# Stage beginnings reordered, and the feed-forward's first rows and first chunk made in the last two blocks of the local attention

## What was changed

- Projection: six blocks of x are loaded ahead instead of two, four of them into buffers of later stages; the start values of the later stages' semaphores are set in eight portions, one after each step, instead of all after the first moments; ScalarE makes a group's high part before the middle part of the group before, and copies V in place of VectorE; the next rows are normalised at a step's beginning.
- Causal attention: the semaphores' start values are set by ScalarE and VectorE instead of VectorE alone; the shift of the first group is made before the early maxima of the second group; GpSimd scales the rotary tables for the first layer in four parts there.
- Local attention: it reads the tables already scaled; the squares, the split of `wo` and the second block's rotation stand elsewhere in the first blocks' order; the feed-forward's loads start at the sixth block from the end instead of the fourth, its moments, normalised rows, transposes, conversion and split are made one to two blocks earlier, and a new function makes its first chunk's products in the last block, in PSUM that both stages share.
- Feed-forward: chunk 0 of step 0 is no longer made there; `w2` is split earlier; the tables of the next layer are loaded and scaled in it.

```diff
@@ -133,7 +135,8 @@
             sp.dma_start(wst[:, :, 512:768], wv.rearrange("(k p) n -> p k n", p=P)).then_inc(w_loaded, 16)
-            sp.dma_start(xin[:, 1], x_t[1]).then_inc(x_loaded[1], 16)
+            for i in range(1, AHEAD):
+                sp.dma_start(blocks[i], x_t[i]).then_inc(x_loaded[i], 16)
             sp.dma_start(K.base[:, :, :, :], K.tables).then_inc(K.zeroed, 16)
...
@@ -168,8 +171,8 @@
                 store_xn(s, j, s // 2)
-                if s + 2 < SUPERS:
-                    sp.dma_start(xin[:, j], x_t[s + 2]).then_inc(x_loaded[j], 16)
+                if s + AHEAD < SUPERS:
+                    sp.dma_start(blocks[s], x_t[s + AHEAD]).then_inc(x_loaded[s], 16)
...
@@ -207,6 +210,8 @@
                         rstd_of(s + 2, j)
+                for t, n in K.starts[s::SUPERS]:
+                    pool.sem_inc(t, n)
...
@@ -235,8 +240,6 @@
                 causal_presets()
-                for t, n in K.starts:
-                    pool.sem_inc(t, n)
...
@@ -249,17 +252,30 @@
+            def high(s, g):
+                act.wait_ge(q_ready, ONE + s * CG + g + 1)
+                act.wait_ge(part_stored[g], ONE + s * 16)
+                act.activation(parts[:, g, 0], pQ[:, g], ACT.Copy).then_inc(part0, 1)
+            def middle(s, g):
+                act.wait_ge(rest_ready, ONE + CG + s * CG + g + 1)
+                act.activation(parts[:, g, 1], rest[:, g], ACT.Copy).then_inc(part1, 1)
             def step(s, j, it, final):
                 for g in range(CG):
-                    u = s * CG + g
-                    act.wait_ge(q_ready, ONE + u + 1)
-                    act.wait_ge(part_stored[g], ONE + s * 16)
-                    act.activation(parts[:, g, 0], pQ[:, g], ACT.Copy).then_inc(part0, 1)
-                    act.wait_ge(rest_ready, ONE + CG + u + 1)
-                    act.activation(parts[:, g, 1], rest[:, g], ACT.Copy).then_inc(part1, 1)
+                    high(s, g)
+                    if g:
+                        middle(s, g - 1)
                     if g == CG - 2 and not final:
                         hi_of(s + 1, 1 - j)
+                middle(s, CG - 1)
+                for v in range(2):
+                    act.wait_ge(v_ready, ONE + s * 2 + v + 1)
+                    if v == 0:
+                        act.wait_ge(v_stored[j], ONE + it * 16)
+                    act.activation(vst[:, j, :, 2 * v:2 * v + 2],
+                                   pV[:, v].rearrange("p n (g c) -> p g n c", g=CG), ACT.Copy).then_inc(v_copied, 1)
...
@@ -299,9 +315,9 @@
             def step(s, j, it, final):
+                if not final:
+                    normalise(s + 1, 1 - j, it + j)
                 for g in range(CG):
-                    if g == 1 and not final:
-                        normalise(s + 1, 1 - j, it + j)
                     u = s * CG + g
...
@@ -310,12 +326,6 @@
                         lo_of(s + 1, 1 - j)
-                for v in range(2):
-                    dve.wait_ge(v_ready, ONE + s * 2 + v + 1)
-                    if v == 0:
-                        dve.wait_ge(v_stored[j], ONE + it * 16)
-                    dve.tensor_copy(vst[:, j, :, 2 * v:2 * v + 2],
-                                    pV[:, v].rearrange("p n (g c) -> p g n c", g=CG)).then_inc(v_copied, 1)
...
@@ -481,6 +494,8 @@
                         split_qkv(pool, W, 0, n - SPLIT_AT)
+                    elif i == len(DIAGONAL) // 2 and 0 <= n - TABLE_AT < TPB // 2:
+                        scale_tables(pool, K, W, 0, scales, n - TABLE_AT)
                     for pair in range(2):
...
@@ -518,7 +533,8 @@
                 load_qkv(sp, W, 0, wqkv)
-                place_shift(0, NJ + NEARLY + 1)
+                load_scales(sp, W, 0, scales, qk_scales)
+                place_shift(0, NJ + 1)
...
@@ -606,10 +622,10 @@
                     maxima(idx, 0, 0, (idx, 0))
+                turn_shift(0, (NJ, 0))
                 load_wait(1, 0)
                 for idx in range(NEARLY):
-                    maxima(idx, 1, 1, (NJ + idx, 0))
-                turn_shift(0, (NJ + NEARLY, 0))
+                    maxima(idx, 1, 1, (NJ + 1 + idx, 0))
...
@@ -669,13 +685,14 @@
+            start_at_one(act, [t for t in mine if t not in by_dve])
             act.sem_inc(p_ready, 2)
...
         def _(dve):
-            start_at_one(dve, mine)
+            start_at_one(dve, by_dve)
             def take_max(idx, job):
...
@@ -720,9 +737,9 @@
                 split(0, NJ)
+                take_shift((NJ, 0))
                 for idx in range(NEARLY):
-                    take_max(idx, (NJ + idx, 0))
-                take_shift((NJ + NEARLY, 0))
+                    take_max(idx, (NJ + 1 + idx, 0))
...
@@ -758,6 +775,20 @@
+def load_scales(sp, W, layer, scales, qk_scales):
+    sp.dma_start(scales[:, :, :], qk_scales[layer][None].broadcast_to([P, 4, LD])).then_inc(W.sems["scales_loaded"], 16)
+def scale_tables(pool, K, W, layer, scales, part):
+    if part == 0:
+        pool.wait_ge(W.sems["scales_loaded"], ONE + (layer + 1) * 16)
+    rows = K.base[:, 2 * part:2 * part + 2].rearrange("p t f d -> p t (f d)")
+    by = scales[:, :, :].rearrange("p f d -> p (f d)")[:, None, :].broadcast_to([P, 2, 4 * LD])
+    pool.tensor_tensor(rows, rows, by, ALU.mult).then_inc(W.sems["tab_ready"], 1)
 def load_qkv(sp, W, layer, wqkv):
...
@@ -871,6 +906,11 @@
                 sp.sem_inc(K.passed, 1)
+                for i in range(2):
+                    sp.wait_ge(S["x1_stored"][i], ONE + (layer * (NW // 2) + SUP) * 16)
+                sp.sem_inc(K.passed, 1)
+                for i in range(2):
+                    load_h(sp, F, layer, X, i, i)
                 feed_constants()
...
@@ -878,14 +918,8 @@
                           .then_inc(F.sems["w1_loaded"], 16)
-                for i in range(2):
-                    sp.wait_ge(S["x1_stored"][i], ONE + (layer * (NW // 2) + SUP) * 16)
-                sp.sem_inc(K.passed, 1)
-                for i in range(2):
-                    load_h(sp, F, layer, X, i, i)
             def step(w, j, it):
-                if w == NW - 4:
+                if w == NW - 6:
                     start_feed()
...
@@ -933,12 +967,8 @@
-            pool.wait_ge(S["w_loaded"], ONE + (layer + 1) * 2 * 16)
-            pool.tensor_tensor(tab[:, :].rearrange("p t f d -> p t (f d)"), base[:, :].rearrange("p t f d -> p t (f d)"),
-                               scales[:, :, :].rearrange("p f d -> p (f d)")[:, None, :]
-                               .broadcast_to([P, TPB, 4 * LD]), ALU.mult).then_inc(S["tab_ready"], 1)
-            pool.wait_ge(S["tab_ready"], ONE + layer + 1)
             inverse_norm(0, 0, 0)
+            pool.wait_ge(S["qkn_ready"], ONE + g0 + 1)
             rope((1, 1, 0))
...
@@ -1015,11 +1044,13 @@
                 copy_k(w, w, 0)
+                if w == 0:
+                    squares(w, w, 0)
                 copy_v(w, w, 0)
-                squares(w, w, 0)
-                if w == 0:
-                    act.wait_ge(S["w_loaded"], ONE + (layer + 1) * 2 * 16)
-                    act.activation(wo_hi[:, :, :], wo_st[:, :, :], ACT.Copy).then_inc(S["w_hi"], 1)
+                if w == 1:
+                    squares(w, w, 0)
+            act.wait_ge(S["w_loaded"], ONE + (layer + 1) * 16)
+            act.activation(wo_hi[:, :, :], wo_st[:, :, :], ACT.Copy).then_inc(S["w_hi"], 1)
             copy_kt(0, 0, 0)
...
@@ -1048,13 +1082,16 @@
                 if late == 0:
-                    feed_weights(0)
+                    feed_rows()
                 if a2:
...
                     copy_p(w, j, it, ch)
+                if late == 1:
+                    feed_weights(1)
+                    feed_weights(2)
                 if a1:
...
@@ -1062,13 +1099,12 @@
                 if late == 0:
-                    feed_weights(1)
-                    feed_weights(2)
+                    feed_high()
                 copy_out(w, j, it)
...
                     turned(*a3)
-                if late == 1:
-                    feed_rows()
+                if late == -1:
+                    feed_weights(0)
...
@@ -1189,8 +1225,6 @@
                 normalise(w, j, it, 1)
-                if late == 1:
-                    feed_normalise()
                 if a1:
...
@@ -1210,9 +1244,11 @@
                 residual(w, j, it)
-                if late == 0:
+                if late == -2:
                     feed_moments()
-                elif late == 1:
+                elif late == -1:
+                    feed_normalise()
+                elif late == 0:
                     feed_lo()
...
@@ -1294,14 +1331,28 @@
                     values(w, j, it, ch)
-                if w == NW - 1:
-                    pe.wait_ge(S["max_ready"], ONE + 2 * (g0 + NW))
-                    pe.wait_ge(F.sems["hn_ready"], ONE + layer * SUPERS + 1)
-                    for k in range(KD):
-                        for n in range(SUP):
```

(131 more changed lines are left out.)

16 lines of the change are left out of this document (5 added, 11 removed).

## The computation

```python
# x: (4, 1024, 256); depth 2, 8 heads of 64, window 128, hidden 682
def proj(W):                                   # 16 heads of 16
    return (x @ W.T).reshape(b, s, H, DK).transpose(0, 2, 1, 3)
Q, K, V = (proj(W_q), proj(W_k), proj(W_v))
scores = jnp.einsum('bhqd,bhkd->bhqk', Q, K) * DK ** (-0.5)
scores = jnp.where(causal, scores, -jnp.inf)
out = jnp.einsum('bhqk,bhkd->bhqd', softmax(scores), V)      # then @ W_o.T
...
def _layer(x, wqkv, qs, ksc, wo, lg, lb, w1, b1, w2, b2):
    h = shift_token(x)                         # second half of the columns from the row before
    q, k, v = jnp.split(h @ wqkv, 3, axis=-1)
    ...
    q = l2norm(q) * qs
    k = l2norm(k) * ksc
    q, k = rotary_xpos(q, k)
    o = local_attention(q, k, v)               # own window and the one before, masked softmax
    x = x + o @ wo
    h = shift_token(x)
    h = layernorm(h) * lg + lb
    a, g = jnp.split(h @ w1 + b1, 2, axis=-1)
    x = x + (a * gelu(g)) @ w2 + b2
    return x
...
xn = _layernorm(x)
s = attention(xn, W_q, W_k, W_v, W_o)
g = silu(ffn(xn, ...))                         # ffn: two of _layer
x = x + s * g
```

## The kernel as it stood

| what | value |
|---|---|
| time, median of 3 | 1955.1 us (1952.26 to 1956.98) |
| the profiled execution, its own time | 1952.97 us |
| its span | 1951.2 us |
| mean granted clock | 0.971 |
| PE busy | 1826.8 us (94%) |
| DVE busy | 1478.0 us (76%) |
| ACT busy | 1204.8 us (62%) |
| POOL busy | 1000.1 us (51%) |
| DMA | 127.06 MB, mean 65 GB/s |

### Its profile

One profiled execution on the slowest core, in us unless ns is written; L12 is line 12 of the kernel. 1 busy time (PEld: TensorE's weight loads), 2 busy tenths in 40 slices (PEclk: granted clock), 3 DMA queues, 4 the chain that ended last, 5 costly groups with the idle time before them and its releaser, 6 DMA issues. The chain is left out here.

```text
span 1951.2 us, 37311 instructions
## 1 busy us (share of the span) xinstructions
PE 1826.8 (94%) x12768; PEld 1305.4 (67%) x12768; DVE 1478.0 (76%) x4131; ACT 1204.8 (62%) x2521; POOL 1000.1 (51%) x801
## 2 busy tenths in 40 slices
PE   5879999999998899999997899979999999889999
PEld 4733333333332688888886788868888888768988
DVE  5777888888882899999997544469999999854543
ACT  3415666666666677777776444347777777754553
POOL 3532223222221777777873444358777778443343
PEclk9968999999999899999998999989999999999999
DMA  6993465464530000000022132110000000241322
GB/s 206 298 201 56 57 79 71 62 85 63 72 48 24 12 26 28 28 28 28 24 61 64 53 96 70 39 32 24 26 28 29 29 28 24 64 123 59 94 76 87
DMA packets 142313, 127.06 MB, mean 65 GB/s; under 512 B 31090, under 2 KB 124718, under 8 KB 141998
## 3 DMA queue, kind: packets, MB, share of 16 engines
q1 hardware_dynamic: 140782, 123.36, 27.7%
q10 hardware_dynamic: 1344, 1.31, 0.2%
HBM read 82.41 MB, written 41.96 MB: 64 GB/s over the span
## 5 line engine op out<-in xcount | busy, mean ns | idle before, releaser
L659 ACT ACTIVATE ca_pr<-ca_pS 128x1024 f32<-128x1024 f32 (+3 forms) x384 | 296.5, 811 | 204.8 <-PE ca_pS L573 164.3
L488 POOL TENSOR_SCALAR_AFFINE_SELECT ca_pr<-ca_pr 128x256 f32<-128x256 f32 x256 | 103.3, 407 | 371.1 <-ACT ca_pr L659 366.8
L687 DVE CUSTOM_DVE_ANT_0 ca_masked<-ca_pR,ca_later 128x256 f32<-128x256 f32 (+3 forms) x512 | 235.9, 485 | 43.7 <-PE ca_pR L549 39.8
L549 PE MATMUL ca_pR<-ca_ks,ca_qs 96*128 96x512 bf16 (+3 forms) x768 | 220.5, 345 | 8.9 <-DVEq L743 5.5
L691 DVE TENSOR_REDUCE ca_mx<-ca_pR 128x1 f32<-128x512 f32 x256 | 175.8, 687 | 24.2 <-PE ca_pR L549 22.4
L573 PE MATMUL ca_pS<-ca_qs,ca_ks 98*128 98x512 bf16 (+3 forms) x768 | 183.7, 330 | 11.0 <-issue 5.8
L549 PEld LDWEIGHTS ca_pR<-ca_ks,ca_qs 96*128 96x128 bf16 x768 | 70.6, 98 | 164.7 <-DVE ca_mx L687 90.6
L906 POOL TENSOR_TENSOR w_tsn<-w_qk,w_tab 128x512 f32<-128x512 f32 x62 | 136.8, 2226 | 67.5 <-DVE w_pn L1124 67.5
L906 POOL TENSOR_TENSOR wb_tsn<-wb_qk,wb_tab 128x512 f32<-128x512 f32 x62 | 136.8, 2226 | 67.5 <-DVE wb_pn L1124 67.5
L594 PE MATMUL ca_pO<-ca_pr,ca_va 128*32 128x512 f32 (+3 forms) x1536 | 164.4, 500 | 1.6 <-POOL ca_pr L488 0.8
L982 ACT ACTIVATE w_pe<-w_sm,w_nmax 128x256 f32<-128x256 f32 (+1 forms) x256 | 123.3, 483 | 66.7 <-DVE w_nmax L1114 66.4
(11 more groups left out here) (293 smaller groups left out, 5424.8 us busy)
## 6 DMA issues: line engine op xcount, KB each, us to landing
QKP<-p_parts SPq DMA_DIRECT2D x32, 384.0 KB, 5.2
ca_qs<-QKP SPq DMA_DIRECT2D x96, 128.0 KB, 6.7
ca_ks<-QKP SPq DMA_DIRECT2D x96, 128.0 KB, 7.3
w_xt<-X SPq DMA_DIRECT2D x64, 128.0 KB, 2.2
X<-w_x SPq DMA_DIRECT2D x64, 128.0 KB, 1.7
f_hh<-X SPq DMA_DIRECT2D x32, 256.0 KB, 6.4
p_xin<-x SPq DMA_DIRECT2D x8, 512.0 KB, 5.9
X<-p_xn SPq DMA_DIRECT2D x8, 512.0 KB, 4.9
```

The lines of the kernel that those rows point to most:

```text
L549: pe.matmul(bank[:, 0:w], qs[0:SHIFT_ROW, u, h, i * P:(i + 1) * P], ks[0:SHIFT_ROW, u, h, k0:k0 + w], start=True, stop=True).then_inc(ring ...
L659: act.activation(pr[:, k % 2, pair, :, 0:w], pS[:, pair, :, 0:w], ACT.Exp, scale=CS).then_inc(p_ready, 1)
L687: dve.tensor_tensor_reduce(masked[:, jb % RING, 0:w], pR[jb % RING][:, 0:w], later[:, 512 - w:512], -1.0, BIG, ALU.add, ALU.min, mx[:, i, ...
```

## Expected

PE was taken to bound the kernel, busy 1826.8 of 1951.2 us, with gains where it idles at stage beginnings. The terms 5 + 3 + 5 + 2 x 4 + 2 x 6 = 33 us gave 1922 us, range 1908 to 1941.

## Measured

Run time went down by 1.5%.

The changed kernel takes 1924.85 us (1922.26 to 1926.7, 4 runs) against 1953.68 us of the kernel before in the same comparison: a ratio of 0.9849, 95% interval 0.9831 to 0.9868, or 28.8 us less. The forecast was 1922 us. The profiled execution spans 1922.8 us at a granted clock of 0.974.

What follows compares the result with a forecast made beforehand.

Steps and rivals of the forecast that it cites:

- GpSimd's stall: Projection, 30 to 40 us: start values dealt out over eight steps and six x blocks loaded ahead gain 5 of 6.5 idle us.
- half of the causal stage's start values set by ScalarE gains 3 us: Causal attention's beginning: PE waits 5.5 us for DVE's start values; sharing them with ScalarE gains 3 us.
- the shift placed first gains 5 us: Causal attention, before the first scores: PE waits 5.8 us; placing the shift before the second group's early maxima gains 5 us.
- the tables, scaled a stage earlier, gain 4 us twice: Each local attention's beginning: of 6.7 us waiting for the first normalised q and k, earlier table scaling gains 4 us.
- the first chunk and rows in the last block gain 6 us, twice: Each feed-forward: 12 matmuls (5.0 us) move into softmax waits, and the 2.9 us stop loses the rows' conversion; 6 us gained.
- The danger that the forecast named: ScalarE and VectorE delay softmax and parts, saturated DMA absorbs the projection's share: 1962 us; slower was given 0.04.

## Afterwards

### Why the prediction was right in its total and wrong in most of its terms

The kernel became 28.8 us faster where 33 us were forecast, and the time lies in the range. But that is luck in part: two terms, 17 us together, gained nothing, and the projection, priced at 5 us, gained about three times as much.

**The main cause is the projection.** It ends 16.8 us earlier (its end and the causal stage's start values together; the first causal product starts at 96.6 instead of 113.4 us), where 5 us were forecast for GpSimd's stall and 3 us for the causal stage's start values. The stall was read rightly and priced too low: with all start values set in one go again, the first causal product came 7.9 us later, and the kernel took 1930.8 us. The forecast took 5 of TensorE's 6.5 idle us in one window of 10 us. Behind the wait TensorE also ran at 1.2 GHz for a while: the granted clock was 0.71 in that window (0.74 with the values in one go again), and eight transposes took 1.97 us there and 1.09 us in later steps. Not priced at all was the new order: ScalarE makes the next group's high part before it waits for VectorE's rest, copies V itself, and the next rows are normalised at the step's beginning. With that alone undone the step's period was 10.6 instead of 9.1 us, and the first causal product came 5.7 us later. The term "half of the causal stage's start values set by ScalarE gains 3 us" was too large: the wait fell from 5.5 to 3.2 us, but with only the projection's order undone it was 4.5 us, so that ScalarE's help is worth about 1 us and the order 1.2 us of these 2.3 us. If these parts add up (7.9, 5.7 and 1.0 us), about 2 us of the 16.8 us are left. They may be the six blocks loaded ahead, which was not run by itself: the time from the fifth step's beginning to the last one's was 34.5 us before and 32.3 us with the old order and the loads ahead.

**The step "the shift placed first gains 5 us" failed, by its queue.** VectorE did copy the shift earlier: 25.6 us after the stage's first product instead of 29.9 us. But the transfer stood behind the loads of the first rows, the weights and the scales in the same queue: it was issued 2.7 us after the copy's end and landed 7.8 us after that, where it had needed 5.1 us before, so that the first scores came 36.8 us after the first product instead of 35.7 us. With the transfer placed ahead of those loads they came 6.4 us earlier, TensorE's wait of 6.2 us was gone, and the kernel took 1918.6 us. The dependence was read, its landing through a shared queue was not. The scales' load is not what delays it: in the kernel without that load (the one that scales the tables at the local attention's beginning) the shift was issued at 124.7 us and the first scores started at 133.7 us. The Trainium skill's page "DMA: Bandwidth & Descriptors", section "Queues, rings and completion order", says that on each DMA engine descriptors are consumed in the order of the ring; the trace agrees: from the shift's issue to the first scores it was 7.8 us behind the loads and 4.1 us ahead of them.

**The causal attention's other 3.1 us are mostly the clock.** From the first scores to the stage's end it needs 480.8 us before and 483.9 us after, for the same products. The last group is made at a granted clock of 0.67 in ten microseconds of the changed kernel:

```profile
590.00:600.00 10.00, 8.92 (x52) 2.86 (x52) 0.68 (x2) 5.64 (x11) 2.79 (x7) 0.67 0.06 13
```

(The columns are the stretch, its length, the busy time of TensorE, its weight loads, VectorE, ScalarE and GpSimd, the granted clock, the DMA share and GB/s.) The kernels with the start values in one go, with the old order in the projection, and with the deviation brought forward show no such fall there, and their stage is 2.5 to 2.7 us shorter than the changed one's; the three others show it (with the shift placed first 0.69, ten microseconds earlier). About 0.5 us of the 3.1 us is left open. That group has short waits of TensorE for ScalarE's exponentials in every kernel. Why the clock falls in one and not in another wasn't found: what differs is when the group starts. Each kernel has one trace, so whether it falls in every execution of the same kernel is open too.

**The step "the tables, scaled a stage earlier, gain 4 us twice" held, and was too small in layer 2.** The stretch fell by 4.1 and 6.5 us, and returned by 3.0 and 5.6 us when the scales' load and the scaling alone were put back; the kernel then took 1933.1 us. GpSimd waited 8.8 us for the loads there before it scaled for 4.6 us, so the loads held the chain as well. The forecast took the wait for the first q and k, 6.7 us, and left 2.7 us of it to the rest of the chain; 2.9 us were left. The four parts of the scaling, 1.3 us each on GpSimd, cost nothing where they now stand: the causal attention and the first feed-forward take 483.9 and 165.2 us with and without them. The forecast missed that in layer 2 a part of the clock comes back as well: granted 0.80 in that stretch before, 0.93 after.

**The step "the first chunk and rows in the last block gain 6 us, twice" failed.** From a layer's first scores to the feed-forward's first product with w2, the stretch that holds all of it, the two layers need 453.0 and 453.3 us before, and 452.8 and 453.3 us after. With the chunk alone put back in the feed-forward they need 452.6 and 451.4 us, and the kernel takes 1923.3 us, so moving it gained nothing. (The kernels whose edits leave the stretch alone show 452.1 to 454.0 us.) The forecast saw TensorE wait up to 4.0 us for the softmax weights in each of the last two blocks and took that as room. In the kernel before these two waits are:

```profile
1041.02 3.53 PE L1257 MATMUL w_pX<-ident,w_pn 128*128 128x128 f32 x16 [3.74 <-DVE w_pn L1124]
...
1054.99 3.51 PE L1257 MATMUL w_pX<-ident,w_pn 128*128 128x128 f32 x16 [4.04 <-DVE w_pn L1124]
```

They are gone, 7.8 us together, but in their place TensorE waits 5.7 us for the feed-forward's normalised rows and 2.1 us for their low part, 7.8 us again. The wait is the end of a chain of VectorE and ScalarE, and the work that feeds the moved products had to be put into that same chain. The price was off too: the forecast's 5.0 us for the 12 products are their spacing at 1.2 GHz; in their new place, at full clock, they took 2.9 us. The changed kernel's VectorE in the last but one block and in the last:

```profile
1026.11 1.38 DVE L1213 TENSOR_SCALAR f_hn<-f_hh,f_mv,f_rstd 128x256 f32<-128x256 f32 x4 [3.28 <-POOL f_rstd L961]
...
1027.61 1.14 DVE L1160 TENSOR_SCALAR w_pn<-w_pe,w_rsum 128x256 f32<-128x256 f32 x4
```

```profile
1040.49 1.22 DVE L1220 TENSOR_TENSOR f_tlo<-f_hf,f_thi 128x1024 fp32r<-128x1024 f32 x1
```

The rows stand ahead of the block's softmax weights (w_pn) and wait 3.28 us for GpSimd, which makes the deviation after its last rotation. So the interval between the last two blocks' scores grew. TensorE's last two scores before:

```profile
1033.65 2.00 PE L1344 MATMUL w_pS<-w_kt,w_qt 64*128 64x256 f32 x16
...
1047.33 2.00 PE L1344 MATMUL w_pS<-w_kt,w_qt 64*128 64x256 f32 x16
```

and after:

```profile
1018.30 2.00 PE L1400 MATMUL f_pre<-w_kt,w_qt 64*128 64x256 f32 x16
...
1036.05 2.00 PE L1400 MATMUL f_pre<-w_kt,w_qt 64*128 64x256 f32 x16
```

The last interval was 13.7 us and is 17.8 us in layer 1 (14.0 and 16.9 us in layer 2). In layer 1 that is 4.1 us lost, against 2.2 us gained from there to the feed-forward's first product of its own (18.5 and 16.3 us) and 3.5 us from there to the first with w2 (38.5 and 35.1 us, with one chunk less to make); the blocks before need 1.3 us more (383.7 instead of 382.4 us from the layer's first scores). In the feed-forward the gain is small because the gate of chunk 0, no longer covered by the products of chunk 0, stands behind VectorE's second rows: TensorE waits, and its clock falls.

```profile
1057.76 0.79 PE L1875 MATMUL f_pre<-f_thi,big_hi 128*128 128x512 f32 x1 [2.43 <-DVE f_af L1728]
1058.36 0.63 PE L1875 MATMUL f_pre<-f_tlo,big_hi 128*128 128x512 f32 x1
...
1060.91 0.40 PE L1875 MATMUL f_pre<-f_tlo,big_hi 128*128 128x512 f32 x1
```

With the deviation made earlier on GpSimd and the gate ahead of the second rows, only 1.3 and 2.3 us came back: TensorE still waited 4.4 us for the rows, and 2.3 us for the gated chunk 1 in place of chunk 0. So freeing two orders moved or shortened the waits and did not end them. That VectorE's and ScalarE's chain bounds the stretch whatever the order is argued from this, not shown; what the shortest order would be was not tried.

**Not forecast: 4.4 us gained in the rest of layer 1's feed-forward.** In step 1 VectorE made the low part of step 2's rows before it added the first outputs to x, and TensorE waited 3.0 us for the latter before; the change puts the low part behind the second output, and that wait is gone from layer 1. In layer 2 it is still there, 3.0 of 3.7 us, since the split of the closing weights stands in the same place (VectorE waits 3.8 us there for ScalarE), and the stretch gained 0.6 us only. This is read from the two traces and was not run by itself; the 1.4 us beyond the wait in layer 1 were not taken apart.

The danger that the forecast named, ScalarE and VectorE delaying softmax and parts, and DMA absorbing the projection's share, was half real: the first came true in the local attention's last blocks, with the 4.1 us above, and DMA did not absorb the projection's share, for its load was spread over a start that had been idle (a share of 0.96 instead of 0.36 from 10 to 20 us, and 0.61 instead of none from 20 to 30 us).

### What to carry to other kernels

A wait of TensorE is room for moved products only if what feeds them isn't made by the engines that the wait is for: price the moved conversions on that chain first, then the products. Treat the issuing queue as an engine of the critical path: a small transfer that ends a wait must stand ahead of the bulk loads that nobody waits for yet. And look for long runs of instructions that the busy rows don't count, such as semaphore increments, which show only as an idle engine released by "issue".

### What the runs showed of the hardware

99 semaphore increments in a row (the forecast said over a hundred) held GpSimd for about 8.2 us in the kernel before, its wait marked "issue" ahead of the first parts: 83 ns each by division. The 101 of the changed kernel, set in one go again, held it for 8.4 us, 83 ns each too. Spread over eight steps they leave no such wait ahead of GpSimd's parts.

Issuing is not free on a loaded queue: three loads of the attention's weights took 6.55 us to issue in the changed kernel, and 1.46 us when they were issued 11 us later, behind the shift.

VectorE's multiplication by the norms (`w_qkn`, 128x1024) took 2.21 us before, while GpSimd worked on the next rotation, and 1.23 us in the changed kernel, where that rotation waits for it. The Trainium skill's page "GPSIMD Engine Reference", section "Specifications", states that GpSimd's SBUF interfaces are shared with VectorE, with contention when VectorE's instruction has two SBUF inputs; these two durations agree. But in the next block of the kernel before, the same multiplication started 0.16 us ahead of GpSimd's rotation and took 1.22 us beside it, so working at the same time is not enough to slow it; in the slow case GpSimd had started 0.13 us ahead.
